# Two-layer attention and mixture-of-experts kernel: layer 0's router weights and second biases applied after the second product, layer-1 logits computed in rows

**Profiler page.** The page is one execution under the profiler, slowest core; times in us unless marked ns, Lnnn a source line. Parts: engine busy times, 40 slices in busy tenths (PEclk is TensorE's granted clock), DMA queues, the critical chain, the costliest instruction groups (busy, mean ns, idle before and its releaser), DMA issues.

```text
span 1092.0 us, 13407 instructions
## 1 busy us (share of the span) xinstructions
PE 1024.7 (94%) x4472; PEld 624.1 (57%) x4472; DVE 722.9 (66%) x1485; ACT 511.9 (47%) x1208; POOL 468.6 (43%) x353
## 2 busy tenths in 40 slices
PE   5799896799999999999999999999999999999988
PEld 2454553366555666556665565556665566655655
DVE  4858766748768577766768486675876757633833
ACT  3453573162663536444473525636265453635222
POOL 4757335444046520655108351285305642054433
PEclk9899999899999999999999999999999999999999
DMA  6140310060133302322033210332022320242051
GB/s 253 31 136 1 107 40 1 1 145 22 36 92 81 87 0 89 81 68 58 10 102 76 68 40 10 118 80 68 20 88 59 80 59 10 80 99 77 20 128 48
DMA packets 34581, 72.77 MB, mean 67 GB/s; under 512 B 4553, under 2 KB 5330, under 8 KB 34130
## 3 DMA queue, kind: packets, MB, share of 16 engines
q1 hardware_dynamic: 33074, 68.59, 23.2%
q10 hardware_dynamic: 1440, 3.35, 0.8%
HBM read 69.04 MB, written 2.88 MB: 66 GB/s over the span
## 4 chain that ended last, share of the span: by engine, by line
PE 75%; issue 9%; DVE 7%; POOL 5%; ACT 4%; DMA 0%; DVEq 0%; POOLq 0%; ACTq 0%
PE ps L704 11%; PE ps L454 7%; PE ps L456 7%; PE ps L455 7%; PE ps L592 6%; PE ps L502 6%; PE ps L515 6%; PE ps L527 5%; POOL pw L1768 3%; PE ps L679 3%; PE ps L600 3%; PE ps L650 2%; PE ps L478 2%; PE ps L485 2%; POOL atc L1762 1%
## 5 line engine op out<-in xcount | busy, mean ns | idle before, releaser
L1768 POOL TENSOR_TENSOR pw<-pw,wb 128x512 f32<-128x512 f32 x64 | 95.5, 1493 | 191.0 <-ACT pw L1034 191.0
L1112 ACT ACTIVATE wide<-ps 128x512 f32<-128x512 f32 x136 | 81.1, 596 | 181.5 <-PE ps L456 180.6
L592 PE MATMUL ps<-pw,w_w 128*128 128x512 f32 x288 | 143.2, 614 | 23.3 <-DVE pw L1408 12.7
L1775 POOL TENSOR_TENSOR atc<-atc,wide 128x512 f32<-128x512 f32 x64 | 83.0, 1297 | 166.4 <-DVE atc L1523 166.4
L993 ACT ACTIVATE pw<-ps,nmax 128x256 f32<-128x256 f32 x256 | 118.2, 471 | 52.2 <-DVE nmax L1344 52.1
L1034 ACT ACTIVATE pw<-ps,w_cols 128x512 f32<-128x512 f32 x144 | 96.2, 688 | 77.4 <-PE ps L456 76.7
L1408 DVE TENSOR_TENSOR pw<-pw,wb 128x512 f32<-128x512 f32 x64 | 68.5, 1070 | 66.3 <-ACT pw L1034 66.2
L1353 DVE COPY pt<-ps 128x512 f32<-128x512 f32 x128 | 85.6, 680 | 32.8 <-PE ps L515 31.7
L1344 DVE TENSOR_REDUCE nmax<-ps 128x4 f32<-128x1024 f32 (+1 forms) x80 | 79.3, 1008 | 37.5 <-PE ps L502 37.5
L515 PE MATMUL ps<-ident,pw 128*128 128x128 f32 x512 | 83.7, 287 | 21.2 <-DVE pt L1353 13.1
L592 PEld LDWEIGHTS ps<-pw,w_w 128*128 128x128 f32 x288 | 52.2, 192 | 89.0 <-issue 46.3
(11 more groups left out here) (223 smaller groups left out, 2154.2 us busy)
## 6 DMA issues: line engine op xcount, KB each, us to landing
wb<-scratch SPq DMA_DIRECT2D x128, 256.0 KB, 4.1
wb<-scratch SPq DMA_DIRECT2D x32, 512.0 KB, 5.4
wide<-scratch SPq DMA_DIRECT2D x16, 512.0 KB, 6.0
xin<-in_x SPq DMA_DIRECT2D x8, 256.0 KB, 2.7
out<-wide SPq DMA_DIRECT2D x8, 256.0 KB, 2.1
w_w<-in_w ACTq DMA_DIRECT2D x1, 1152.0 KB, 11.3
wb<-in_w SPq DMA_DIRECT2D x1, 1152.0 KB, 12.1
w_ed<-in_ed ACTq DMA_DIRECT2D x1, 1024.0 KB, 17.2
```

Source lines behind the costliest of these rows:

```text
L592: pe.matmul(bank(ACC), w2[:, e, c, :], hid[:, n % 4, :], start=n == 0, stop=n == 2 * E0 + 1).then_inc(*DOWN0.one)
L1768: pool.tensor_tensor(hid[:, n % 4, :], hid[:, n % 4, :], wb[:, e, :], ALU.mult).then_inc(*HID_POOL.one)
L1775: pool.tensor_tensor(hh[h], hh[h], sgl[:, (c + 1) % 3, :], ALU.mult).then_inc(*HH_POOL.one)
```

**Old kernel.**

- median of 3 runs: 1097.27 us (1093.94 to 1098.17)
- the profiled execution: 1093.47 us, span 1092.0 us
- granted TensorE clock, mean: 0.989
- TensorE matmuls busy: 1024.7 us (94%), 4472 records
- VectorE busy: 722.9 us (66%)
- ScalarE busy: 511.9 us (47%)
- GpSimd busy: 468.6 us (43%)
- chain that ended last: TensorE 75%, issue 9%, VectorE 7%, GpSimd 5%, ScalarE 4%

**Computes.**

```python
# layer 0: 8 routed experts of width 256, the best 2 of a token count, and a shared expert
router_logits = flat @ router_w + router_b
...
weights = jnp.zeros_like(router_probs).at[jnp.arange(T)[:, None], topk_idx].add(topk_probs)
sh = jax.nn.gelu(flat @ sw1 + sb1, approximate=False)
shared_out = (sh @ sw2 + sb2) / N_SHARED
h1 = jax.nn.gelu(jnp.einsum('td,edh->teh', flat, rw1) + rb1[None], approximate=False)
expert_out = jnp.einsum('teh,ehd->ted', h1, rw2) + rb2[None]
mixed = jnp.einsum('ted,te->td', expert_out, weights)
return (shared_out + mixed).reshape(b, s, d)
# layer 1: 32 experts, of which only the gate is touched here
logits = jnp.einsum('th,eh->te', x, gate_w)
scores = jax.nn.sigmoid(logits)
...
# the whole
x = x + attention0(xn) + experts0(xn)     # xn: layer norm of x
x = x + attention1(xn) + experts1(xn)     # xn: layer norm of the new x
```

**Change tried.** In layer 0 the hidden tiles go to the second products unweighted. Each routed expert has its second products in a PSUM bank of its own (0 or 1, in turn), and VectorE forms (bank + second bias) x router weight into one SBUF tile `out0`, which GpSimd adds to `acc0`. The shared expert and the attention's output stay in bank 7, and VectorE adds them with the shared bias (`join0`) and the last expert (`lay0`). The product for the biases is gone. First products alternate between two banks in place of four. The rotary part of the queries stays in PSUM until it is added. The layer-1 logits are computed with tokens on partitions, so that their turn and one copy go. Orders and banks on all engines are rearranged accordingly, and `y0r` has a tile of its own.

```diff
-        UPS0 = (4, 5, 0, 1)
+        UPS0 = (4, 5)
+        DOWNS0 = (0, 1)
...
             def down0(s, e):
                 w.wait_ge(LOADED["w2"], 16)
+                k = ACC if e == E0 else DOWNS0[e % 2]
                 for c in range(2):
                     n = 2 * place0(e) + c
-                    if e == E0:
-                        w.wait_ge(*GELU.at(s, n))
-                    else:
-                        w.wait_ge(*(HID_POOL if c else HID_DVE).at(s, e))
-                    if n == 0:
-                        take(ACC)
-                    pe.matmul(bank(ACC), w2[:, e, c, :], hid[:, n % 4, :], start=n == 0,
-                              stop=n == 2 * E0 + 1).then_inc(*DOWN0.one)
-                freed[ACC] = LAY0.at(s)
+                    w.wait_ge(*GELU.at(s, n))
+                    if c == 0:
+                        take(k)
+                    pe.matmul(bank(k), w2[:, e, c, :], hid[:, n % 4, :], start=c == 0,
+                              stop=c == 1 and e < E0).then_inc(*DOWN0.one)
+                freed[k] = JOINED0.at(s) if e == E0 else WEIGHTED0.at(s, e)
...
             def attention_out(s):
...
-                w.wait_ge(LOADED["b2"], 16)
-                w.wait_ge(*WT0.at(s))
-                pe.matmul(bank(ACC), b2[:, :], wt0[:, :], start=False, stop=False).then_inc(*BIAS_OUT.one)
...
-                pe.matmul(bank(k)[0:E1, :], gw[:, :], y1f[s], start=True, stop=True).then_inc(*LOGITS1.one)
-                freed[k] = LOGITS1_COPIED.at(s)
-
-            def turn_logits1(s, k):
-                w.wait_ge(*LOGITS1_COPIED.at(s))
-                take(k)
                 for t in range(TILES):
-                    m = pe.matmul(bank(k)[:, t * E1:(t + 1) * E1], wt1[0:E1, t * P:(t + 1) * P],
-                                  ident[0:E1, 0:E1], start=True, stop=True)
-                m.then_inc(*LOGITS1_TURNED.one)
+                    m = pe.matmul(bank(k)[:, t * E1:(t + 1) * E1], y1f[s][:, t * P:(t + 1) * P], gw[:, :],
+                                  start=True, stop=True)
+                m.then_inc(*LOGITS1.one)
                 freed[k] = TANH1.at(s)
...
             def experts1(s):
                 x, n, more = s - 1, s + 1, s < LAST
                 up1(x, -1)
+                up1(x, 0)
                 rows0(s, 6)
-                up1(x, 0)
...
-            def lay0(s):
-                w.wait_ge(*DOWN0.at(s))
-                copy(lay[:, :], bank(ACC), LAY0)
...
-            def hidden(s, e):
-                n = 2 * place0(e)
-                w.wait_ge(*GELU.at(s, n))
+            def weigh0(s, e):
+
+                w.wait_ge(LOADED["cols"], 16)
+                w.wait_ge(*DOWN0.at(s, 2 * place0(e) + 1))
                 w.wait_ge(*wb_layer0(e // 2, s))
-                dve.tensor_tensor(hid[:, n % 4, :], hid[:, n % 4, :], wb[:, e, :],
-                                  ALU.mult).then_inc(*HID_DVE.one)
+                if e == 0:
+                    w.wait_ge(*WEIGHED.at(s))
+                else:
+                    w.wait_ge(*SCRATCH2.at(s))
+                    if e > 1:
+                        w.wait_ge(*ADDED0.at(s, e - 2))
+                dve.scalar_tensor_tensor(
+                    out=out0 if e else acc0, in0=bank(DOWNS0[e % 2]), scalar=cols[:, C_B2 + e:C_B2 + e + 1],
+                    in1=wb[:, e, :], op0=ALU.add, op1=ALU.mult).then_inc(*WEIGHTED0.one)
+
+            def join0(s):
+
+                w.wait_ge(*ATTENTION_OUT.at(s))
+                w.wait_ge(*ADDED0.at(s))
+                dve.scalar_tensor_tensor(
+                    out=acc0, in0=bank(ACC), scalar=cols[:, C_B2 + E0:C_B2 + E0 + 1], in1=acc0,
+                    op0=ALU.add, op1=ALU.add).then_inc(*JOINED0.one)
+
+            def lay0(s):
+                w.wait_ge(*JOINED0.at(s))
+                w.wait_ge(*WEIGHTED0.at(s))
+                dve.tensor_tensor(lay[:, :], acc0, out0, ALU.add).then_inc(*LAY0.one)
...
-            def hidden(s, e):
-                n = 2 * place0(e) + 1
-                w.wait_ge(*GELU.at(s, n))
-                w.wait_ge(*wb_layer0(e // 2, s))
-                pool.tensor_tensor(hid[:, n % 4, :], hid[:, n % 4, :], wb[:, e, :],
-                                   ALU.mult).then_inc(*HID_POOL.one)
+            def add0(s, e):
+                w.wait_ge(*WEIGHTED0.at(s, e))
+                pool.tensor_tensor(acc0, acc0, out0, ALU.add).then_inc(*ADDED0.one)
...
             def experts0(s):
                 n, more = s + 1, s < LAST
-                for e in range(E0):
-                    hidden(s, e)
-                    if more and e in (2, 3, 5, 6):
-                        rope_turn(n, (0, 0, 0, 1, 0, 2, 3)[e])
-                    if e in (1, 4):
-                        normalise(s, 2 * (e // 4))
-                        normalise(s, 2 * (e // 4) + 1)
+                if more:
+                    rope_turn(n, 0)
+                add0(s, 1)
+                if more:
+                    rope_turn(n, 1)
+                normalise(s, 0)
+                add0(s, 2)
+                if more:
+                    rope_turn(n, 2)
+                normalise(s, 1)
+                add0(s, 3)
+                if more:
+                    rope_turn(n, 3)
+                normalise(s, 2)
+                add0(s, 4)
+                normalise(s, 3)
+                add0(s, 5)
+                add0(s, 6)
```

More of the change, by code:

```diff
@@ L34 @@
 PAIR_SWAP = [i ^ 1 for i in range(32)]
-C_LN0G, C_LN0B, C_B1, C_UVB, C_GAMMA, C_BETA, C_OB, C_LN1G, C_LN1B = 0, 1, 2, 20, 23, 25, 27, 28, 29
-COLS = 30
+C_LN0G, C_LN0B, C_B1, C_UVB, C_GAMMA, C_BETA, C_OB, C_LN1G, C_LN1B, C_B2 = 0, 1, 2, 20, 23, 25, 27, 28, 29, 30
+COLS = 39
 def place0(e):
@@ L145, in two_layers @@
         y1r = sb("y1r", [P, TILES, D])
+        y0r = sb("y0r", [P, TILES, D])
         stats = sb("stats", [P, 2, TILES, 6])
@@ L161, in two_layers @@
         wr0 = sb("wr0", [P, TILES, E0])
-        wt0 = sb("wt0", [E0 + 1, TOK])
+        wt0 = sb("wt0", [E0, TOK])
         qka = sb("qka", [P, 2, TOK])
@@ L180, in two_layers @@
         wden = pt[0:HEADS, 0, 4:8, :].rearrange("p a q -> p (a q)")
+        acc0 = lay
+        out0 = pt[:, 0, 4:8, :].rearrange("p a q -> p (a q)")
         def rows_of(ap):
             return ap.rearrange("p (t d) -> p t d", d=D)
-        y0r = [rows_of(wide[:, 2, :]) if s == 1 else pw[:, 1, 0:2, :].rearrange("p a (b d) -> p (a b) d", d=D)
-               for s in range(STEPS)]
         z1r = orow = rows_of(wide[:, 3, :])
@@ L273, in two_layers @@
         UP0, GELU, DOWN0 = (event(n, 2 * (E0 + 1)) for n in ("up0", "gelu", "down0"))
-        HID_DVE, HID_POOL = event("hid_dve", E0), event("hid_pool", E0)
-        ATTENTION_OUT, BIAS_OUT = event("attention_out"), event("bias_out")
+        WEIGHTED0, ADDED0 = event("weighted0", E0), event("added0", E0 - 2)
+        ATTENTION_OUT, JOINED0 = event("attention_out"), event("joined0")
         LAY0, ROWS0, X1, X1S = event("lay0"), event("rows0"), event("x1"), event("x1s")
-        LOGITS1, LOGITS1_COPIED, LOGITS1_TURNED, TANH1, WEIGHTS1, WEIGHTS1_TURNED, WT1 = (
-            event(n) for n in ("logits1", "logits1_copied", "logits1_turned", "tanh1", "weights1",
-                               "weights1_turned", "wt1"))
+        LOGITS1, TANH1, WEIGHTS1, WEIGHTS1_TURNED, WT1 = (
+            event(n) for n in ("logits1", "tanh1", "weights1", "weights1_turned", "wt1"))
         UV, UV_SILU, AFFINE, SWAPPED1, TURNED1, ROPED1 = (event(n, k) for n, k in (
@@ L351, in weights_layer0 @@
                     w.wait_ge(*(wb_layer0(k, 0) if s == 1 else wb_layer1(RING + k, s - 2)) if s else (WB[k], 0))
-                sp.dma_start(scratch0, wt0[0:E0, :]).then_inc(*SCRATCH0.one)
+                sp.dma_start(scratch0, wt0[:, :]).then_inc(*SCRATCH0.one)
                 w.wait_ge(*SCRATCH0.at(s))
@@ L357, in weights_layer0 @@
                     if s == 1:
-                        w.wait_ge(*HID_DVE.at(0, 2 * k + 1))
-                        w.wait_ge(*HID_POOL.at(0, 2 * k + 1))
+                        w.wait_ge(*WEIGHTED0.at(0, 2 * k + 1))
                     elif s:
@@ L374, in weights_layer1 @@
                 elif s < LAST:
-                    w.wait_ge(*HID_DVE.at(s + 1, 2 * k + 1))
-                    w.wait_ge(*HID_POOL.at(s + 1, 2 * k + 1))
+                    w.wait_ge(*WEIGHTED0.at(s + 1, 2 * k + 1))
                 else:
@@ L459, in turn_y0 @@
                 w.wait_ge(*Y0_ROWS.at(s))
-                turn_rows(y0r[s], k, Y0_TURNED, Y0_LOW.at(s))
+                turn_rows(y0r, k, Y0_TURNED, Y0_LOW.at(s))
             def turn_z0(s, k):
@@ L479, in project @@
                           start=True, stop=True).then_inc(*PROJECTED.one)
-                freed[k] = STRAIGHT.at(s, p)
+                freed[k] = (ROPED if s else STRAIGHT).at(s, p)
             def values(s, t, k):
@@ L554, in turn_logits0 @@
                 for t in range(TILES):
-                    m = pe.matmul(bank(k)[:, t * E0:(t + 1) * E0], wt0[0:E0, t * P:(t + 1) * P],
```

(182 more changed lines are left out.)

5 lines of the change are left out of this document (removed).

**Estimate beforehand.** TensorE was taken to bound the kernel: 16 us of removed queue plus 11 of returned waits less 8 of new waits gives 19, so 1097 becomes about 1078 us, 8 times in 10 between 1067 and 1091.

**After the run.** Change in run time: -4.1%.

The changed kernel took 1051.93 us (median of 4, 1051.31 to 1052.56), the kernel before, in the same comparison, 1097.54 us (1093.94 to 1098.17). The ratio is 0.9591, with a 95% interval of 0.9569 to 0.9613: faster by 45.6 us where 19 us were forecast. The time lies 15 us under the low end of the range. The two profiled executions have spans of 1092.0 and 1051.0 us, so the traces explain 41.0 us; the kernel before runs between 1094 and 1098 us, and its profiled execution was at the fast end.

A forecast was written before the change was run, and what follows sets the result against it.

The forecast's parts named there:

- What bounds the kernel: Whole kernel: TensorE, busy 94% of the span, sets the time; other engines' work counts only where TensorE waits for it.
- The removed products: TensorE queue: layer-0 bias product 9.0 us, turn of layer-1 logits 8.6, logits product 8.3 less 8.6: 17.3, worth about 16.
- The cut for overlap: TensorE queue: consecutive records overlap a little, so 17.3 us of removed products is worth about 16 us.
- the new logits: Layer-1 logits: two long records a step become eight that each move 32 columns, charged 8.6 us like the turning.
- The waits of the second products: Layer 0: second products wait only for GELU; 11 us of 23.3 returned, as VectorE's order around step 1 stays crowded.
- The new waits: TensorE at first-product banks, bank 1 and VectorE's finishing of the sum: 1 us in each of eight steps, 8 us.
- The way to a slower kernel: Single buffer between weighing and adding: GpSimd's chain holds TensorE 4 us in seven steps, giving 1109 us; held unlikely.

**Why the prediction was right in its direction and wrong in its size.**

**The main cause.** Two gains of like size add up on a TensorE that is busy for 94% of the span. With the bias product left out and the layer-1 logits in rows, and so without their turn and ScalarE's copy of them, the kernel took 1073.2 us, 21.3 us less than the 1094.5 us of the kernel before beside it. With the second products of layer 0 waiting for GELU alone, multiplications of the same size still running on VectorE and GpSimd beside them, it took 1073.9 us, 20.5 us less. With both it took 1051.9 us, 42.6 us less. The changed kernel also took 1051.9 us, in a comparison where the kernel before took 1097.5 us; the 3 us between the two gains are that difference.

**What bounds the kernel: right.** The forecast said that TensorE's queue sets the end and that work of other engines counts only where TensorE waits. The chain of work confirms it, with 88% on TensorE after.

**The removed products: right in kind, a little small.** The forecast was 17.3 us from busy times, cut to 16 for overlap. Summing starts to next starts in both traces, without idle, the attention's output with the bias fell from 36.6 to 27.2 us, the turn of the logits from 8.0 us to nothing, and the logits from 7.8 to 6.5 us: 9.4 + 8.0 + 1.3 = 18.7 us. The layer-1 products next to the turn ran shorter too, the values by 1.3 us and the second products by 0.9 us, and they did so by as much where these products alone were taken out. That makes 20.9 us, and the kernel without these products gained 21.3 us (20.0 between the profiled executions). The cut for overlap was wrong, and the new logits were charged 8.6 us where they take 6.5.

**The waits of the second products: the step that failed.** The forecast counted only 11 us of the 23.3 as gain, because VectorE's order around step 1 stays crowded, and then took 8 us off for new waits, so that 3 us of the waits remained as a gain. It thus wrote off 12 + 8 = 20 us, where new waits took 9.4. Three things were off. First, all 23.3 us went, also the 2.3 us among them that were waits for GELU and not for a weighted tile: the second products have no idle time ahead of them in the trace after. Crowding did return some, but at other instructions: in step 1 TensorE waits 4.1 us for the router weights of layer 1, and 3.8 us for GELU to free one of the two banks of first products. Net of all new waits, idle time fell by 13.9 us, where the forecast had 3.

Second, a wait costs more than its idle time. Step 4 of the kernel before has two waits of 0.49 and 0.59 us in its second products, and those 36 records take 12.72 us of queue without the idle. With the waits alone removed they take 12.35 us, 0.37 us less for the two waits; the 12.24 us after have another 0.11 us from the bias product, which stood ahead of one of them. Over the kernel the second products' queue time fell by 5.0 us (108.7 to 103.7), though their number and shape are the same. In a dense stretch four of these records take 1.88 us: each lasts 0.59 us, and the next starts 0.43 us after it, so that only the last one counts in full. The Trainium skill states in "TensorE: Matmul & The Clock Gate", section "Step-by-step: what each phase is for", that a product's drain hides behind the fill of the next, and that a product that stands alone cannot hide it. The trace agrees in direction, with the 0.37 us.

Third, some waits also cost clock. This is TensorE's timeline of the kernel before around its longest wait in step 7, and below it three windows (us, then busy time and records of TensorE, weight loads, VectorE, ScalarE and GpSimd, then the granted clock, DMA share and GB/s):

```profile
962.10 1.02 PE L592 MATMUL ps<-pw,w_w 128*128 128x512 f32 x2
...
965.79 1.97 PE L592 MATMUL ps<-pw,w_w 128*128 128x512 f32 x2 [2.67 <-POOL pw L1768]
```

```profile
962.00:965.00 3.00, 1.12 (x4) 0.25 (x2) 1.07 (x1) 0.98 (x2) 3.00 (x3) 1.00 0.00 0
966.00:969.00 3.00, 3.00 (x6) 1.68 (x6) 0.00 (x0) 0.00 (x0) 0.96 (x1) 0.50 0.00 0
970.00:973.00 3.00, 3.00 (x13) 1.86 (x11) 0.49 (x1) 1.30 (x3) 2.26 (x2) 1.00 0.09 22
```

After 2.67 us without a product the granted clock is 0.50, the level of 1.2 GHz. Records of first products start 0.42 us apart there, and 0.23 us apart in the later window, at 2.4 GHz:

```profile
967.99 0.63 PE L455 MATMUL ps<-y0c,w 128*128 128x512 f32 x1
968.41 0.63 PE L456 MATMUL ps<-y0c,w 128*128 128x512 f32 x1
...
972.17 0.39 PE L455 MATMUL ps<-y0c,w 128*128 128x512 f32 x1
972.40 0.39 PE L456 MATMUL ps<-y0c,w 128*128 128x512 f32 x1
```

With the waits alone removed, the stretch in this step from the first second product to the last fell from 34.45 to 29.91 us, 4.5 us for a wait of 2.67, so that 1.9 us came on top of the idle time. In the changed kernel, which has no bias product either, it is 28.65 us. In step 1 no clock was gained: the granted clock is 0.93 from 150 to 225 us before, and 0.92 from 150 to 212 us after.

**The new waits: near in sum by luck, wrong in place.** The forecast allowed 1 us in each of eight steps. All idle time but the second products' 23.3 us rose by 23.3 - 13.9 = 9.4 us. It isn't spread: in the steady steps the one wait that the shared bank brings, for the last weighed product, is at most 0.2 us each, and nearly all the rest falls in step 1. Its largest piece, at the router weights of layer 1 (5.6 us against 1.2 before), was not among the causes that the forecast named.

**The way to a slower kernel did not come.** The forecast gave a small chance to the case that the single buffer between weighing and adding holds TensorE 4 us in each of seven steps. VectorE does wait there for GpSimd's addition ahead of a weighing, for 14.4 us in all, but no second product waits for a bank:

```profile
L1390 DVE SCALAR_TENSOR_TENSOR pt<-ps,w_cols,wb 128x512 f32<-128x512 f32 x64 | 47.8, 747 | 88.0 <-PE ps L589 73.6 <-POOL pt L1765 14.4
```

**What the sum would have been.** 20.9 of removed products and their neighbours, 23.3 of waits and 5.0 of shorter second products of layer 0 make 49.2 us, less 9.4 of new waits 39.8; the remaining 1.2 of the 41.0 us between the traces is the net of smaller changes in the queue time of other products, such as the projections (1.0 shorter).

**What the lighter work is worth.** Leaving the multiplications out altogether, where only the wait had been removed, gave another 8.2 us (1073.9 to 1065.7), of which 4.8 us is the wait at the router weights in step 1. The change keeps weighing and adding in their place. How much of this it gets, and how much its new waits cost it, was not measured by itself: the kernel with the two edits, multiplications of the old size and the old orders ends at the same time.

**What to carry to other kernels.**

Where one engine's queue is nearly full, price a removed instruction by the time from its start to the next start, and don't discount it; the products next to it may run shorter too, as they did here by 2.2 us. Here a wait between two products cost its idle time, about 0.2 us on top, and in step 7 a stretch at half clock; if the operand of a product can be scaled after the product, the product no longer has to wait for the scaling. When a wait disappears, look in the same step for the next place where the two engines meet: here 6.8 us of it came back there when VectorE still had a multiplication of the same size for each expert.

**What the runs showed of the hardware.**

Additions of the same size differ by a factor of two and more on VectorE by where their inputs lie and by what GpSimd does meanwhile. These are the additions of the rotary part of the queries, before with both inputs in SBUF, and after with one in PSUM:

```profile
L1336 DVE TENSOR_TENSOR qr<-qr,qka 128x512 f32<-128x512 f32 x30 | 42.0, 1400 | 0.0
```

```profile
L1310 DVE TENSOR_TENSOR qr<-ps,qr 128x512 f32<-128x512 f32 x28 | 19.0, 679 | 0.0
```

The mean fell from 1400 to 679 ns. Single additions of the first kind took 0.68 us while GpSimd stood still and up to 1.78 us while it worked; those of the second kind took 0.68 us in either case. The Trainium skill says in "GPSIMD Engine Reference", section "1. Specifications", that GpSimd shares its SBUF interfaces with VectorE, with contention for instructions that have two SBUF inputs; the trace agrees, with these numbers. For the total it mattered little here: the kernel with the two edits alone kept the old additions and took the same time.
